# Transposing the gathered rows of an expert unit one unit ahead of their products instead of two

**Profiler page.** How to read it: one execution, slowest core, us unless ns; L and a number is a source line. 1 busy time by engine, 2 the same in 40 slices (tenths; PEclk the granted TensorE clock), 3 DMA queues, 4 the chain that set the end, 5 groups by cost and what they waited for, 6 DMA issues and landing times.

```text
span 917.1 us, 17313 instructions
## 1 busy us (share of the span) xinstructions
PE 759.0 (83%) x6173; PEld 536.9 (59%) x6173; DVE 567.2 (62%) x1511; ACT 442.5 (48%) x764; POOL 364.5 (40%) x523
## 2 busy tenths in 40 slices
PE   3388989989989999999999956159888898889893
PEld 2145545546555555555455433158878888878883
DVE  5377766787778678877677582345545555545551
ACT  3025655655656556556546621054455555544541
POOL 4713332353362353443533732304444444444444
PEclk9678999999999999999999985579999999999997
DMA  4848587185473772762656201455666666666653
GB/s 121 179 60 177 72 144 134 52 158 117 87 171 68 137 165 59 140 129 64 137 103 208 72 12 58 139 173 127 137 132 145 140 139 139 139 132 129 137 99 35
DMA packets 99675, 109.31 MB, mean 119 GB/s; under 512 B 10951, under 2 KB 87240, under 8 KB 99592
## 3 DMA queue, kind: packets, MB, share of 16 engines
q1 hardware_dynamic: 85176, 89.26, 44.0%
q0 software_dynamic: 14416, 18.95, 12.2%
HBM read 69.69 MB, written 38.10 MB: 118 GB/s over the span
## 4 chain that ended last, share of the span: by engine, by line
PE 35%; DVE 22%; DMA 22%; issue 8%; ACT 7%; SPq 3%; POOL 2%; POOLq 1%; DVEq 0%; ACTq 0%
DMA out_rows<-y_sb,rows_sb 12%; DVE mx L997 7%; PE ps L505 5%; DMA rows_sb<-rows_d 5%; PE ps L543 4%; PE ps L581 4%; PE ps L484 3%; PE ps L528 3%; PE ps L724 3%; DMA stacks<-parts_d 3%; ACT probs L777 2%; PE ps L507 2%; PE ps L712 2%; DVE stats L923 2%; SPq L358 2%
## 5 line engine op out<-in xcount | busy, mean ns | idle before, releaser
L997 DVE TENSOR_REDUCE mx<-ps 128x1 f32<-128x512 f32 (+3 forms) x352 | 222.5, 636 | 115.2 <-PE ps L507 114.3
L777 ACT ACTIVATE probs<-ps 128x512 f32<-128x512 f32 x320 | 188.0, 598 | 185.8 <-PE ps L528 182.8
L1383 POOL TENSOR_SCALAR_AFFINE_SELECT probs<-probs 128x256 f32<-128x256 f32 (+1 forms) x320 | 119.3, 379 | 240.0 <-ACT probs L777 238.8
L1472 POOL DMA_INDIRECT out_rows<-y_sb,rows_sb x78 | 123.5, 1583 | 197.0 <-DVE y_sb L1311 169.7
L505 PE MATMUL ps<-stacks 96*128 96x256 bf16 (+3 forms) x512 | 143.1, 315 | 33.8 <-DMA stacks<-parts_d 17.6
L528 PE MATMUL ps<-stacks 99*128 99x512 bf16 (+3 forms) x512 | 123.2, 303 | 2.9 <-ACT probs L777 2.8
L543 PE MATMUL ps<-probs,v_aug 128*32 128x256 f32 (+1 forms) x1536 | 110.4, 361 | 0.1
L505 PEld LDWEIGHTS ps<-stacks 96*128 96x128 bf16 x512 | 50.6, 100 | 97.1 <-DVE mx L997 51.2
L507 PE MATMUL ps<-mask_bf,ident_bf 128*128 128x128 bf16 x512 | 103.0, 226 | 0.0
L724 PE MATMUL ps<-w_hi,hT_hi 128*128 x312 | 93.8, 301 | 8.8 <-issue 8.1
L877 ACT ACTIVATE stacks<-ps 128x512 f32<-128x512 f32 x78 | 46.6, 598 | 112.4 <-PE ps L712 112.4
(11 more groups left out here) (158 smaller groups left out, 1438.1 us busy)
## 6 DMA issues: line engine op xcount, KB each, us to landing
stacks<-parts_d SPq DMA_DIRECT2D x192, 128.0 KB, 5.8
stacks<-in_L_ffn_w SPq DMA_DIRECT2D x39, 512.0 KB, 4.4
parts_d<-parts SPq DMA_DIRECT2D x32, 384.0 KB, 4.3
rows_sb<-rows_d SPq DMA_DIRECT2D x39, 258.0 KB, 2.8
x_in<-in_L_attn_x SPq DMA_DIRECT2D x8, 512.0 KB, 9.5
x_res<-in_L_attn_x SPq DMA_DIRECT2D x8, 512.0 KB, 5.8
out_rows<-x_res SPq DMA_DIRECT2D x8, 512.0 KB, 4.4
stacks<-in_L_ffn_w SPq DMA_DIRECT2D x4, 1024.0 KB, 10.3
```

The lines of the kernel that those rows point to most:

```text
L777: act.activation(probs[:, g % 2, u, :], ps[:, BANK_ST + u % 2, :], ACT.Exp, scale=SCALE).then_inc(exp_done, 1)
L997: dve.tensor_reduce(mx[:, i, h:h + per], bank.rearrange("p (h k) -> p h k", h=per), AX, ALU.max).then_inc(max_taken, 1)
L1383: pool.affine_select(out=view, in_=view, compare_op=ALU.is_ge, fill=0.0, base=0, pattern=pattern, channel_multiplier=-1).then_inc(masked, 1)
L1472: pool.indirect_dma_start(out, bass.IndirectOffsetOnAxis(ap=rows_sb[:, i % NSLOT, r, D + 1:D + 2].bitcast(U32), axis=0), y_sb[:, i % NSLOT ...
```

**Timings so far.**

- median of 3 runs: 916.96 us (910.89 to 923.42)
- the profiled execution: 919.01 us, span 917.1 us
- TensorE matmul busy over the span: 759.0 us (83%)
- VectorE, ScalarE, GpSimd busy: 567.2, 442.5, 364.5 us
- TensorE busy from 740 to 790 us: 44.31 of 50 us, granted clock 1.00
- DMA share of that stretch: 0.65, 140 GB/s

**Task.**

```python
x = L0_attn_x                                              # (8, 512, 256)
x = x + attn(layernorm(x), c_attn_w, c_attn_b, c_proj_w, c_proj_b)
t = layernorm(x)                                           # the tokens of the experts
logits = tokens @ router_w.T
topk_vals, topk_idx = jax.lax.top_k(logits, TOP_K)         # TOP_K = 2 of 8
weights = jax.nn.softmax(topk_vals, axis=-1)
h = jnp.einsum('td,edf->etf', tokens, w1)                  # 256 -> 512
h = jax.nn.gelu(h, approximate=False)
out_all = jnp.einsum('etf,efd->etd', h, w2)                # 512 -> 256
output = jnp.sum(weights[:, :, None] * gathered, axis=1)   # of the chosen two
```

**Change tried.** TensorE transposes unit 0 alone before the loop, and inside it unit i + 1 in place of i + 2, still between the up product of unit i and the down product of unit i - 1. The cuts of the rows on ScalarE (rows_high) and VectorE (rows_low) move with it. Slots, banks, loads, waits and the amount of work stay.

```diff
             rows_transposes(0)
-            rows_transposes(1)
             for i in range(NUNIT):
                 up(i)
-                if i + 2 < NUNIT:
-                    rows_transposes(i + 2)
+                if i + 1 < NUNIT:
+                    rows_transposes(i + 1)
                 if i:
                     down(i - 1)
             down(NUNIT - 1)
...
             rows_high(0)
-            rows_high(1)
             w1_high_part(1)
             for i in range(NUNIT):
                 gelu(i, 0)
                 hidden_high(i, 0)
                 gelu(i, 1)
-                if i + 2 < NUNIT:
-                    rows_high(i + 2)
+                if i + 1 < NUNIT:
+                    rows_high(i + 1)
                 hidden_high(i, 1)
...
             rows_low(0)
-            rows_low(1)
             w1_low_part(1)
             for i in range(NUNIT):
                 hidden_low(i, 0)
-                if i + 2 < NUNIT:
-                    rows_low(i + 2)
+                if i + 1 < NUNIT:
+                    rows_low(i + 1)
                 hidden_low(i, 1)
```

**Forecast.** The prediction took a 15.1 us scatter-add loop over two units to bound the expert stage, not TensorE's work. Waits of 27.7 us less 3.7 us gave 917 - 24 = 893 us, range 884 to 903.

**Outcome.** The edit saved 5.1% of the run time.

| | before | after |
|---|---|---|
| median | 914.78 us (4 runs, 910.89 to 923.42) | 868.79 us (4 runs, 868.4 to 870.22) |
| ratio | | 0.9488 (95% interval 0.9416 to 0.956) |
| span of the profiled execution | 917.1 us | 868.3 us |
| TensorE busy | 759.0 us | 740.7 us |
| DMA share, 700 to 760 us | 0.65, 141 GB/s | 0.77, 175 GB/s |

What follows compares the result with a forecast made beforehand.

Steps and rivals of the forecast that it cites:

- What binds, and that the loop lets go: Expert stage: the scatter-add loop of 15.1 us sets 7.56 us per unit; covering three units gives 5.0 us, no longer binding.
- That the shorter lead is long enough: Before each up product: eT_hi and eT_lo must be ready within one down product (2.9 us), leaving some 1.7 us.
- The danger named: Every up product waits about 0.7 us for eT_lo; over 35 units about 917 us; chance of within 2%: 0.24.
- TensorE's own time per unit: Expert stage after the change: products of 2.84 to 3.10 us, transposes 0.67, issue 0.3, so about 6.7 to 6.8 us.
- sum by waits: Expert stage: 22.5 us of waits for rows, two more of 1.6 us each, about 2 us at the start; 27.7 us.
- The 3.7 us taken back for late rows and crowding: Expert stage: 3.7 us off the gain for rows still late, at changes of expert, and for transfers crowded together.
- The 2 us at the start: Start of expert stage: about 2 us gained, as the second unit's transposes no longer stand before the first product.

**Why the gain was forecast at half its size.**

**The main cause.** Before the change a loop held TensorE: scatter-add of a result, load of new rows into the slot it frees, transposes, cuts on ScalarE and VectorE, scaling, scatter-add. It took 15.1 us and covered two units, and TensorE waited 22.5 us for rows from 640 to 905 us. Transposed one unit ahead, the same slots cover three units, and TensorE waited 0.2 us for rows from 625 to 840 us. The gain is 46 us and not 24 us because a stalled turn also holds time that the profile books as busy or as issue; a smaller share, read from the traces and not tested by a run, lies in the clock, which fell with some stalls. It is the number of units in the loop that counts, not the order as such: with transposes still two units ahead but a sixth slot and a fourth buffer for w1 the kernel took 868.18 us (ratio 0.94), against 868.79 us (0.9488) for the changed kernel, and with transposes one unit ahead but a slot fewer it took 911.98 us (0.9939).

**What binds, and that the loop lets go: right.** The kernel before was said to be held by this loop and not by TensorE's work. In it, taking work off TensorE's turn (the register load moved forward) gave a ratio of 0.9994: the time went into a longer wait for the rows.

**That the shorter lead is long enough: right.** One down product of 2.9 us was said to suffice for eT_hi and eT_lo, the high and the low part of the transposed rows. TensorE waited for eT_lo twice, 3.0 us in all, in the first two units, and never after. The danger named, a wait of 0.7 us at every up product, did not occur.

**TensorE's own time per unit: wrong, and this is the step that failed, together with the sum by waits that rests on the same reading.** The prediction put it at 6.7 to 6.8 us, as 2.84 to 3.10 us for each product, 0.67 us for the transposes and 0.3 us of issue. Those were durations from turns that had stalled. Six turns of the trace before had not stalled (two of them at 654.24 and 660.43 us, 6.19 us apart), and they take 0.47 or 0.48 us from the last up matmul over the transposes to the first down matmul. After the change, successive turns lie about 6.15 us apart (two of them at 735.57 and 741.72 us), with the same 0.47 us: the transposes overlap with both products. The forecast had thus left the busy part of the stalled turns, and their issue gaps, in a kernel without stalls.

What those are worth was measured. With TensorE made to wait for its own up product at each turn, and for no transfer, so that its pipeline ran empty, the changed kernel took 899.64 us, with the granted clock at 1.00 from 620 to 860 us. Of the 30.9 us between 899.64 and 868.79 us, 20.9 us are the register load of the down product that the wait holds back (878.76 us with that load ahead of the wait), and 10.0 us the drain and refill of the pipeline. The turns say the same: 0.56 us and 0.28 us each, or 21 and 11 us over 38 turns.

The Trainium skill says in "TensorE: Matmul & The Clock Gate", in the part on what happens when a matmul is issued, that the drain of one matmul overlaps the fill of the next, so that one alone costs more than one in a stream. The traces agree: matmuls of 0.28 us start 0.12 us apart in a product, and a drained turn costs 0.28 us more even without the register load.

**The sum by waits: too small.** The forecast of 24 us counted 22.5 + 3.2 us of waits for rows and 2 us at the start, less 3.7 us. The waits for rows were sized right: 25.5 us of idle time at the transposes went. But from the last up matmul to the product behind the transposes 44.2 us were saved over the stage. The sum put at nothing the idle time before the down products (8.3 us went, less a new wait of 1.5 us for eT_lo) and 12.1 us that the profile booked as busy.

**The 3.7 us taken back for late rows and crowding: not seen.** DMA rose from 0.65 to 0.77 of its engines, loads of rows slowed from 2.7 to 3.2 us and scatter-adds from 4.4 to 5.0 us, and TensorE waited 0.2 us for rows from 625 to 840 us. Three units at 6.15 us give the loop 18.5 us, so it had room.

**The 2 us at the start: not gained.** The first up product starts 2.6 us after the first transposes in place of 2.9 us, as it now waits 1.49 us for eT_lo, and the second up product waits another 1.54 us.

**The clock: left out.** Four times in the kernel before, late in a stall of 1.5 to 2.9 us or right behind it, the granted clock fell to half, 1.2 GHz. That cost at most 6.8 us in all; after the change the clock is 1.00 from 620 to 850 us. The Trainium skill, in the same page's section on HAM oscillation, describes waits for DMA that put the clock back to half for the work behind them; these four places agree in kind. No run changed the clock alone, so this share is read from the traces and not shown by experiment.

**What to carry to other kernels.**

To price the removal of a stall, take the engine's period from a turn that did not stall (the kernel before had six, with 0.47 or 0.48 us from the last up matmul to the first down one), not from the parts of stalled turns: idle time is only what the profile could see of the stall. Count over how many units each reuse loop spans; one more buffer, or one unit less of lead, can lift it, but another loop may stand close behind (here the w1 load in the same queue). Where TensorE sets the pace, put its register loads ahead of a semaphore wait that may block.

**What the runs showed that was not expected.**

- A register load behind a blocking wait cost TensorE 0.56 us each time (899.64 against 878.76 us in all), of which the profile booked 0.2 to 0.6 us as "issue" (10.2 us over 34 turns). Where another loop set the pace the same load cost nothing (ratio 0.9994).
- A sixth slot alone gave 888.77 us. Loads of w1 and of rows share one queue in program order, and the loads of w1, which waited 139.4 us in total for their buffer, held back the rows behind them. Shortening one loop showed the next.
- The length of a stall alone does not say whether the clock falls with it: a wait of 1.47 us for rows (821 us) was followed by half clock, waits of 1.56 and 1.61 us (614 and 629 us) were not.
